# One piece of small VectorE work per turn, and TensorE's transposes four turns later, in an attention stage

### What does this kernel compute?

```python
def attention_part(x, Wp, bp, W1, b1, W2, b2):          # x: 16 images of 48 x 48 tokens, 96 channels
    x = x + (pos @ Wp + bp)[None]
    xf = x.reshape(16, 2304, 96)
    scores = jnp.einsum('bnd,bmd->bnm', xf, xf)
    attn = jax.nn.softmax(scores, axis=-1)
    out = jnp.einsum('bnm,bmd->bnd', attn, xf)
    out = jax.nn.relu(out @ W1 + b1) @ W2 + b2
    out = out.reshape(x.shape) + x                       # the residual
    mean = jnp.mean(out, axis=(1, 2, 3), keepdims=True)  # one mean and variance per image
    var = jnp.var(out, axis=(1, 2, 3), keepdims=True)
    return (out - mean) * jax.lax.rsqrt(var + EPS)

def recurrent_part(x, ...):
    xn = layernorm(x) * ln_g + ln_b                      # over the 96 channels of each token
    ...                                                  # four GRU scans over 2304 tokens, gates, projection
    return x + y

y = recurrent_part(attention_part(x, ...), ...)
```

### Which lines change?

VectorE's small work is cut into one piece per turn, the steps of a normalisation unit are moved apart, and three other constants change. `pre_part` is a new semaphore that orders each statistics piece behind its residual piece. The arithmetic and the number of instructions that compute are the same.

```diff
-AT_ADD_KEYS = 40
+AT_ADD_KEYS = 6
-AT_ROWS = (86, 14, 32, 50, 60)
+AT_ROWS = (86, 14, 32, 50, 61)
+AT_RESIDUAL = 9
-AT_XHAT = (21, 31, 41, 51, 61)
-FINISH = AT_XHAT[-1] + 6
-PROLOGUE = AT_ADD_VALUES[0]
+AT_XHAT = (20, 31, 42, 53, 64)
+XH_HI, XH_LO, X2, XH_T, XH_COPY = 4, 5, 6, 7, 8
+FINISH = AT_XHAT[-1] + XH_COPY + 2
+PROLOGUE = AT_ADD_KEYS
...
     def before_in_bank_1(self, i, first, tail):
-        events += [(AT_XHAT[u] + 3, "xhT_done", -1, u) for u in range(XU)]
+        events += [(AT_XHAT[u] + XH_T, "xhT_done", -1, u) for u in range(XU)]
...
# ScalarE
-                    if s == AT_XHAT[u] + 1:
+                    if s == AT_XHAT[u] + XH_HI:
                         t = xh_tiles(u)
                         act.wait_ge(sem("xhat_done"), b * XU + u + 1)
...
-                    if AT_QUERIES <= i < AT_QUERIES + NC:
-                        high_queries(n, i - AT_QUERIES)
+                    for c in range(NC):
+                        if i == AT_QUERIES + 2 * c:
+                            high_queries(n, c)
...
# VectorE
-            def residual(b, j):
+            def residual(b, j, i):
...
-                for i, t in enumerate(tiles(j)):
+                if i < n:
+                    t = tiles(j)[i]
                     last = dve.scalar_tensor_tensor(out=pre[:, t, :], in0=ps_2[:, i, 0:D], scalar=rden[:, i:i + 1],
                                                     in1=xp[:, t, :], op0=ALU.mult, op1=ALU.add)
-                last.then_inc(sem("pre_done"), 1)
+                    if i == n - 1:
+                        last.then_inc(sem("pre_done"), 1)
+                    else:
+                        last.then_inc(sem("pre_part"), 1)
...
+            def tail(b, j, m):
+
+                if AT_RESIDUAL <= m < AT_RESIDUAL + CT:
+                    residual(b, j, m - AT_RESIDUAL)
+                if AT_RESIDUAL < m <= AT_RESIDUAL + CT:
+                    token_stats(b, j, m - AT_RESIDUAL - 1)
+                if m == (AT_RESIDUAL + 3 if j == NC - 1 else AT_RESIDUAL + CT + 1):
+                    token_moments(b, j)
...
-                    if s == AT_XHAT[u]:
-                        if u == 0:
+                    if 0 <= s - AT_XHAT[u] < len(t):
+                        m = t[s - AT_XHAT[u]]
+                        if m == 0:
                             dve.wait_ge(sem("x2_free"), (b + 1) * 16)
-                        for m in t:
-                            last = dve.tensor_scalar(norm[:, m, :], pre[:, m, :], tok_mv[:, m, 0:1], rstd[:, m:m + 1],
-                                                     ALU.subtract, ALU.mult)
-                        last.then_inc(sem("xhat_done"), 1)
-                    elif s == AT_XHAT[u] + 2:
+                        last = dve.tensor_scalar(norm[:, m, :], pre[:, m, :], tok_mv[:, m, 0:1], rstd[:, m:m + 1],
+                                                 ALU.subtract, ALU.mult)
+                        if m == t[-1]:
+                            last.then_inc(sem("xhat_done"), 1)
+                    if s == AT_XHAT[u] + XH_LO:
...
-                    elif s == AT_XHAT[u] + 4:
+                    h = s - AT_XHAT[u] - XH_COPY
+                    if h in (0, 1):
...
-                        for h in range(2):
-                            last = dve.tensor_copy(xhT[:, w, h, :],
-                                                   ps_xh[0:D, h * XG * P:h * XG * P + len(t) * P].rearrange(
-                                                       "c (w t) -> c w t", t=WIN))
-                        last.then_inc(sem("xhT_done"), 1)
-                    elif s == AT_XHAT[u] + 5:
+                        last = dve.tensor_copy(xhT[:, w, h, :],
+                                               ps_xh[0:D, h * XG * P:h * XG * P + len(t) * P].rearrange(
+                                                   "c (w t) -> c w t", t=WIN))
+                        if h == 1:
+                            last.then_inc(sem("xhT_done"), 1)
+                    if s == AT_XHAT[u] + X2:
...
-                    if j and m == 9:
-                        residual(b, j - 1)
-                    elif j and m == 10:
-                        token_stats(b, j - 1)
-                    elif j and m == 11:
-                        token_moments(b, j - 1)
+                    if j:
+                        tail(b, j - 1, m)
...
-                if n is not None and AT_QUERIES < i <= AT_QUERIES + NC:
-                    low_keys(n, i - AT_QUERIES - 1)
+                for c in range(NC):
+                    if n is not None and i == AT_QUERIES + 2 * c + 1:
+                        low_keys(n, c)
...
# TensorE
-                    if s == AT_XHAT[u] + 3:
+                    if s == AT_XHAT[u] + XH_T:
                         pe.wait_ge(sem("xh_lo_done"), b * XU + u + 1)
                         bank_1_free(b + 1, s, False, tail)
```

More of the change, by code:

```diff
@@ L233, in before_in_bank_1, with images @@
         events += [(AT_XHAT[u] + 3, "xhT_done", -1, u) for u in range(XU)]
+        real = []
+        for at, name, image, k in events:
+            past = k < 0 or image < 0
+            if (first and past) or (tail and not past):
+                continue
+            real.append((at, name, image * NC + k + 1))
+        return max(e for e in real if e[0] < i)[1:]
+def images(engine, iteration):
+    for i in range(PROLOGUE, STEPS):
+        iteration(None, 0, i)
+    for i in range(STEPS):
+        iteration(0, 1, i)
+    with engine.Fori(1, B - 1) as b:
+        for i in range(STEPS):
+            iteration(b, b + 1, i)
+    for i in range(STEPS):
+        iteration(B - 1, None, i)
@@ new lines @@
+BANKS = 4
+STEPS = NC * NT
+KEYS = ((4, 5, 6, 7, 0, 8, 1, 9, 2, 10, 3, 11, 12, 13, 14, 15, 16, 17),
[4 rows of a table added]
+V_ORDER = (1, 0, 2, 3, 4)
+AT_VALUES = (78, 82, 86, STEPS + 1, STEPS + 12)
+AT_ADD_VALUES = (30, 48, 66, 84, STEPS + 11)
+AT_ADD_KEYS = 6
+AT_QUERIES = 57
+AT_FIRST_ROWS, AT_FIRST_HALVES = 62, 80
+AT_CHUNK_MAX = (85, 13, 31, 49, 57)
+AT_ROWS = (86, 14, 32, 50, 61)
+AT_BROADCAST = (1, 16, 37, 53, 70)
+AHEAD = 2
+AT_RESIDUAL = 9
+AT_MEAN, AT_VAR, AT_LN = 13, 16, 18
+AT_XHAT = (20, 31, 42, 53, 64)
@@ new lines, with __init__, tile, stores @@
+XH_HI, XH_LO, X2, XH_T, XH_COPY = 4, 5, 6, 7, 8
+FINISH = AT_XHAT[-1] + XH_COPY + 2
+PROLOGUE = AT_ADD_KEYS
+HIGH_ON_VECTOR = (None, None, None, 4, 2)
+SMALL = 7
+class Plan:
+    def __init__(self):
+        cells = [(j * NT + i, (m, j)) for j in range(NC) for i, m in enumerate(KEYS[j])]
+        self._tile = [tile for _, tile in cells]
+        self.step = {tile: g for g, tile in cells}
+        rows = [[] for _ in range(STEPS)]
+        for j in range(1, NC - 1):
+            part = [(t, c) for c in range(j, NC) for t in range(j * CT, (j + 1) * CT)]
+            for n, tile in enumerate(part):
+                rows[(j - 1) * NT + (n * 12 // len(part) if j == 1 else 2 + n * 10 // len(part))].append(tile)
+        for n, t in enumerate(range((NC - 1) * CT, NT)):
+            rows[(NC - 2) * NT + n].append((t, NC - 1))
+        for n, tile in enumerate((t, c) for c in range(NC - 1) for t in range(CT)):
+            rows[AT_FIRST_ROWS + n * 18 // 16].append(tile)
+        for t in range(CT):
+            rows[AT_FIRST_HALVES + t].append((t, NC - 1))
+        self._rows = rows
+        self.directs = sum(self.direct(g) for g in range(STEPS))
+        self.stored = STEPS - self.directs
+        self.direct_rank, self.stored_rank = {}, {}
+        for g in range(STEPS):
+            rank = self.direct_rank if self.direct(g) else self.stored_rank
+            rank[g] = len(rank)
+        self.stored_before = [sum(not self.direct(g) for g in range(j * NT)) for j in range(NC)]
+        self.high_rank, counts = {}, [0, 0]
+        for g in range(STEPS):
+            self.high_rank[g] = counts[self.high_on_scalar(g)]
+            counts[self.high_on_scalar(g)] += 1
+        self.highs_dve, self.highs_act = counts
+        self.last_use = [max(self.step[t, NC - 1] for t in range(c * CT, min(NT, (c + 1) * CT))) for c in range(NC)]
+        emitted, maxed, self._born = [], [], {}
+        for at in range(AT_FIRST_ROWS - STEPS, AT_FIRST_ROWS):
+            i = at % STEPS
+            following = [self._tile[at + AHEAD]] if 0 <= at + AHEAD < STEPS and self.direct(at + AHEAD) else []
+            emitted += following + rows[i]
+            for tile in rows[i]:
+                self._born[tile] = at
+        for at in range(AT_FIRST_ROWS - STEPS, AT_FIRST_ROWS + 2):
+            following = [self._tile[at + AHEAD]] if 0 <= at + AHEAD < STEPS and self.direct(at + AHEAD) else []
+            maxed += [tile for tile in rows[(at - 2) % STEPS] if self._born[tile] == at - 2] + following
+        self.order = {tile: k for k, tile in enumerate(emitted)}
+        self.max_rank = {tile: k for k, tile in enumerate(maxed)}
+        assert len(self.order) == len(self.max_rank) == STEPS
+        kept = [tile for tile in emitted if self.stores(tile)]
```

(87 more changed lines are left out.)

### Where does the old version spend its time?

The page is one execution under the profiler, slowest core; times in us unless marked ns, Lnnn a source line. Parts: engine busy times, 40 slices in busy tenths (PEclk is TensorE's granted clock), DMA queues, the critical chain, the costliest instruction groups (busy, mean ns, idle before and its releaser), DMA issues.

```text
span 8541.4 us, 284396 instructions
## 1 busy us (share of the span) xinstructions
PE 7061.7 (83%) x106306; PEld 5535.2 (65%) x106306; DVE 5992.0 (70%) x22162; ACT 5037.3 (59%) x17252; POOL 1924.5 (23%) x1708
## 2 busy tenths in 40 slices
PE   8888888888888885777777777777888898888988
PEld 5555555555555554666666666666777777777777
DVE  5666666666676764666666666666888888888887
ACT  6666666666666663555555555555555555565555
POOL 5655655655665660000000000000000000000000
PEclk9888888888888885555555555555555555555555
DMA  0111111111111111000000000000111111111111
GB/s 22 18 17 17 21 17 17 17 17 17 17 17 17 17 17 26 17 17 17 16 16 17 17 17 16 15 17 23 56 52 54 55 55 55 53 53 55 55 55 54
DMA packets 481061, 245.16 MB, mean 29 GB/s; under 512 B 317407, under 2 KB 451423, under 8 KB 479169
## 3 DMA queue, kind: packets, MB, share of 16 engines
q1 hardware_dynamic: 480804, 242.66, 12.5%
HBM read 143.48 MB, written 99.09 MB: 28 GB/s over the span
## 4 chain that ended last, share of the span: by engine, by line
PE 40%; ACT 10%; DVE 9%; issue 2%; DMA 0%; ACTq 0%; DVEq 0%
PE ps_rz L1260 10%; PE ps_rz L1264 7%; PE ps_rz L1262 6%; DVE new L1179 4%; DVE h_hi L1181 4%; ACT z L1116 4%; ACT cand L1121 3%; PE ps_g L1283 3%; PE ps_ns L1260 3%; PE ps_ns L1262 3%; PE ps_ns L1264 3%; PE ps_g L1302 2%; ACT zc L1118 2%; PE ps_rz L1248 1%; PE ps_rz L1250 1%
## 5 line engine op out<-in xcount | busy, mean ns | idle before, releaser
L1260 PE MATMUL ps_rz<-h_hi,wh_hi 97*128 97x16 f16 x18432 | 1586.3, 177 | 995.6 <-DVE h_hi L1181 937.9
L1260 PEld LDWEIGHTS ps_rz<-h_hi,wh_hi 97*128 97x128 f16 x18432 | 1215.8, 104 | 1571.1 <-DVE h_hi L1181 1555.7
L1262 PE MATMUL ps_rz<-h_hi,wh_lo 97*128 97x16 f16 x18432 | 1539.1, 174 | 0.0
L1103 ACT ACTIVATE hist<-state 96x64 f32<-96x64 f32 x2304 | 736.1, 319 | 1064.8 <-DVE state L1183 1064.8
L1262 PEld LDWEIGHTS ps_rz<-h_hi,wh_lo 97*128 97x128 f16 x18432 | 1242.5, 105 | 0.0
L1168 DVE TENSOR_TENSOR t<-ps_ns,r 96x64 f32<-96x64 f32 x2304 | 508.7, 221 | 1020.6 <-ACT r L1113 1020.6
L1264 PE MATMUL ps_rz<-h_lo,wh_hi 96*128 96x16 f16 x18432 | 1215.7, 176 | 0.0
L1260 PE MATMUL ps_ns<-h_hi,wh_hi 97*128 97x16 f16 x9216 | 1047.6, 174 | 0.0
L1262 PE MATMUL ps_ns<-h_hi,wh_lo 97*128 97x16 f16 x9216 | 1047.4, 174 | 0.0
L588 DVE TENSOR_REDUCE part_max<-ps_s 128x1 f32<-128x512 f32 x512 | 353.8, 691 | 846.5 <-PE ps_s L782 844.5
L414 POOL TENSOR_TENSOR p_lo<-kept_full,p_hi 128x512 fp32r<-128x512 f32 x640 | 825.2, 1301 | 469.6 <-ACT p_hi L487 293.1
(11 more groups left out here) (166 smaller groups left out, 19731.6 us busy)
## 6 DMA issues: line engine op xcount, KB each, us to landing
state_scratch<-hist SPq DMA_DIRECT2D x288, 192.0 KB, 2.1
xw<-xhat_scratch SPq DMA_DIRECT2D x288, 96.0 KB, 2.0
h_fw<-state_scratch SPq DMA_DIRECT2D x144, 192.0 KB, 2.9
h_rv<-state_scratch SPq DMA_DIRECT2D x144, 192.0 KB, 2.8
xT<-in_xT SPq DMA_DIRECT2D x16, 864.0 KB, 15.7
x_raw<-in_x SPq DMA_DIRECT2D x16, 864.0 KB, 5.5
x_scratch<-norm SPq DMA_DIRECT2D x16, 864.0 KB, 4.7
xhat_scratch<-xhT SPq DMA_DIRECT2D x16, 864.0 KB, 14.9
```

The source lines that it names most:

```text
L1103: act.activation(hist[c][:, f, :, :, j], state[c][:, :].rearrange("d (k b) -> d k b", k=DK), ACT.Copy).then_inc(sem(f"hist_done{c}"), 1)
L1260: pe.matmul(out, wh_hi[:, w, :], h_hi[c][:, cols], start=(g == 2 and k == 0), stop=False, skip_group_check=True)
L1262: pe.matmul(out, wh_lo[:, w, :], h_hi[c][:, cols], start=False, stop=False, skip_group_check=True)
```

### What were the times without the change?

| what | value |
|---|---|
| median of 3 executions | 8569.81 us (8558.06 to 8570.66) |
| the profiled execution: its own time | 8543.23 us |
| its span in the profile | 8541.4 us |
| PE, busy share of the span | 83% |
| DVE, ACT, POOL, busy share | 70%, 59%, 23% |

### What happened to the run time?

New time over old: 0.9926, so faster.

| | kernel before | changed kernel |
|---|---|---|
| median of 15 executions each | 8557.66 us (8527.10 to 8570.66) | 8492.08 us (8450.93 to 8529.90) |
| ratio to the kernel before | | 0.9926, 95% interval 0.9910 to 0.9942 |
| the profiled execution, span | 8541.4 us | 8512.2 us |

The change takes 65.6 us off the medians. Nearly all of it is in the attention stage: `img_mv` is written once per image, its first start is at 270.1 us in both, and its sixteenth at 3213.2 us before and at 3187.3 us after, 26 of the 29 us.

The account below looks back on a forecast made before the run. TensorE was taken as nearest its limit in the attention stage, so only its gaps could yield time. Minus 85, minus 30, plus 35 and plus 10 us sum to minus 70 us: 8500 us, between 8445 and 8560.

Parts of the forecast that it names:

- no work is added or removed: Whole kernel: the change was said to leave the amount of work as it was, so this got no term.
- time can be won only from TensorE's gaps: Attention stage: TensorE, nearest its limit, has 13% of gaps, about 400 us, the only time to win.
- The transposes' wait: Attention stage: TensorE's 92.4 us wait for `xh_lo` should all but vanish with two turns between them, minus 85 us.
- The bank waits: Attention turns 39, 50, 61: TensorE waits for VectorE's second copy, 0.7 us for each of 48 times, plus 35 us.
- Even VectorE work: Attention stage: without 2 us bunches VectorE hands over maxima and differences evenly; a fifth of the `p_lo` wait, minus 30 us.
- GpSimd's wait for the residual: Attention stage: GpSimd's `add_values` now waits for a residual piece of the same turn, plus 10 us.

### Why the time was forecast and the reasons were not

The forecast was 8500 us, 70 us less than the 8570 us measured until then; the change brought 65.6 us (8557.66 to 8492.08 us, ratio 0.9926, 0.9910 to 0.9942). That the number came out was luck: one large gain, of 1.4 to 1.7%, was missing from the sum, and what the sum did count came to a loss of 0.7 to 0.9% in place of a gain of 70 us.

**The main cause is a constant that the sum left out.** GpSimd adds the positions to the next image's keys in five pieces of 1.3 us. The kernel before does so in turns 40 to 48, the changed kernel in turns 6 to 14. With that constant alone changed (and the run-up to the first image starting with it), the kernel before took 8420.65 us in place of 8543.83 us, ratio 0.9857 (0.9842 to 0.9872). With that constant alone taken back, the changed kernel took 8619.75 us, ratio 1.0092 (1.0079 to 1.0106). So the move of the additions makes the kernel 1.4 to 1.7% faster (0.9926 over 1.0092 is 0.9835), and everything else in the change makes it 0.7 to 0.9% slower. The prediction wrote that no work is added or removed, which is so, and gave the moved additions no term; it did not ask what they ran beside.

**How it acts.** Turns 40 to 48 are short, 1.8 us each where the additions are away (from 1485.0 to 1499.2 us of that trace). GpSimd has a `p_lo` of 1.3 us in each and, in the kernel before, an addition of 1.3 us in every second, and runs without a break from 1542.2 to 1548.7 us of the trace. VectorE's `xh_lo`, whose two inputs both lie in SBUF, stands in that stretch for 4.33 us, against a median of 0.55 us; with the additions early it is 1.27 us there. TensorE's transposes wait for it, and `p_lo` is late too: from 1536 to 1564 us TensorE is busy for 19.75 of 28 us, 71%, for 84 products; with the additions early the same stretch takes 23 us. In turns 6 to 14 a turn is 2.2 us long even with the additions in it (the five start from 1406.5 to 1424.5 us), and no `xh_lo` stands there. The Trainium skill, "SBUF — State Buffer", section "Who interferes with whom", says that a VectorE instruction with two SBUF inputs contends with a GpSimd instruction that reads SBUF, and that the one which holds the shared ports shuts the other out; the 4.33 us agree with it.

**Most of the time came back as clock, not as waits.** The prediction said that time can be won only from TensorE's gaps, and counted each at its own length. With the additions alone moved, the stage from the first to the sixteenth image took 116.6 us less, and 99.3 us of that are shorter products, 17.3 us shorter gaps. Between 300 and 3100 us TensorE is idle for 339 us in the kernel before and for 344 us with the additions early, and yet it does 4.2% more products, since each is busy for 247.1 ns in place of 258.0 ns: the granted clock is 0.90 in place of 0.86. The page of the kernel before was also misread ahead of the change: it shows the clock at nine tenths in the first slice only and at eight tenths in the other slices of the attention stage, so there was clock to win. Its line, and that with the additions early:

```profile
PEclk9888888888888885555555555555555555555555
PEclk9889998988998975555555555555555555555555
```

In the changed kernel the move of the additions was worth 92.1 us over the same images, and there gaps had a larger part, 41.9 us beside 50.2 us of shorter products.

The clock has two levels, 2.4 and 1.2 GHz, and can fall behind a stretch with gaps, as ten-microsecond pieces of the kernel before show (PE busy, clock, DMA share, GB/s):

```profile
1600.00:1610.00 10.00, 9.74 (x50) 1.00 1.46 127
1610.00:1620.00 10.00, 6.45 (x46) 0.96 0.10 26
1620.00:1630.00 10.00, 9.71 (x27) 0.50 0.01 3
1630.00:1640.00 10.00, 9.04 (x21) 0.50 0.00 1
1640.00:1650.00 10.00, 10.00 (x36) 0.84 0.00 1
1650.00:1660.00 10.00, 10.00 (x46) 1.00 0.00 0
```

Behind 3.55 us of gaps, none of them over 1.4 us, stand 20 us at the lower level, where products of 512 columns start 0.43 us apart. Not every such stretch costs as much: from 1540 to 1560 us TensorE is busy for 11.75 of 20 us only, and the clock of these and the next ten microseconds is 0.88, 0.84 and 0.77. The Trainium skill, "TensorE: Matmul & The Clock Gate", Part 1, says that the clock follows how busy TensorE has lately been, between two levels only; the pieces from 1600 to 1640 us agree. The wide scatter of the changed kernel goes with the clock too: the execution of 8450.93 us had a mean clock of 0.644 over its span, that of 8529.90 us 0.636.

**The transposes' wait did go, but was worth less than its length.** The prediction had minus 85 us for it. The wait fell as said, from 92.4 to 16.5 us, minus 75.9 us. With the transposes and copies four turns later and nothing else changed, the kernel took 8499.74 us against 8537.59, minus 38 us (ratio 0.9963, 0.9950 to 0.9976), while the wait for `p_lo` rose from 152.7 to 172.2 us and 88.0 us of waits around the transposes' bank came up (53.4 us for the copies, 34.6 us for the first MLP product to be read). Moreover the wait was in part itself a result of the additions, by way of the long `xh_lo`: in the kernel before with these moved alone it is 64.2 us.

**The bank waits were seen, and sized at a third.** TensorE has to wait for VectorE's copies before it can write into the same bank again. The prediction had 0.7 us for each of 48 such waits, 35 us. The trace shows 45 waits and 117.3 us, 2.6 us each, up to 4.0 us. Before the longest kind of these waits, at 1551 to 1555 us of the trace, VectorE has the rest of the chunk's maximum (one instruction for four elements per partition took 1.18 us) and of its statistics ahead of the copies, where the prediction had put a maximum and a difference only. But starting the units two turns earlier, which leaves 40.7 us of these waits, took 8479.38 us (ratio to the kernel before 0.9941, 0.9927 to 0.9955, against 0.9926) and so won nothing that could be measured: the wait for `p_lo` rose to 160.0 us.

**Even VectorE work was not a gain.** The prediction had minus 30 us for a smoother `p_lo`, from VectorE's work in single pieces. That wait did fall by 44 us, but the normalisation in single pieces with its late transposes, alone, made the kernel slower, 8561.21 us against 8537.59 (ratio 1.0030, 1.0018 to 1.0043). The spread residual, statistics and keys with the early additions gave 0.9880 (0.9862 to 0.9898), not better than the additions alone, 0.9857. GpSimd's wait for the residual before it adds the positions to the values was put at 10 us; it is 2.0 us.

**What stays open.** The additions' effect was not split between the long `xh_lo` and the late `p_lo`. With these moved alone the transposes' wait for `xh_lo` falls by 28.2 us and that for `p_lo` by 8.2 us, which speaks for the first, but that TensorE's gaps beside the additions let its clock fall is argued from the traces and was not tested by itself. The 0.7 to 0.9% that the rest costs is split only coarsely. The normalisation's part costs 0.3% with the additions late (1.0030) and 0.5% with them early (0.9926 over 0.9880). The spread residual, statistics and keys cost 0.6% with them late (1.0092 over 1.0030) and 0.2%, within the noise, with them early (0.9880 over 0.9857). Why they cost it is open: the bank waits are the visible candidate, but the run that took most of them away was not faster. Nor is it settled why some gaps are followed by a stretch at half clock and others are not.

### What carries over to other kernels?

When a change moves several things, list everything that changed its turn, also on the engine that is far from busy, and ask what each runs beside in the old place and in the new: here a constant that looked like a detail of GpSimd outweighed the change's whole named purpose, and only one-constant runs showed it. Here extra work was cheap where the turns are long and no VectorE instruction with two SBUF inputs that TensorE waits for stands beside it. Look at the granted clock behind a gap as well as at the gap, and compare two kernels between the same two points of the work, busy and idle time apart, since equal idle time hid 4% more products in the same time here.

### What did the runs show of the hardware?

- A VectorE subtraction with both inputs in SBUF (128x384) took 0.55 us in the median and 4.34 us at the longest in the kernel before, and 4.33 us in the stretch shown, where GpSimd's two-input instructions of 1.3 us ran back to back beside it. Its lateness was charged to VectorE in the list of waits.
- Products of 512 columns started 0.24 us apart at the upper clock and 0.43 us apart behind a gap of 3.68 us, where the granted clock was 0.50 for 3 us.
- The same TensorE idle time in 2800 us (339 and 344 us) went with a mean clock of 0.86 in one kernel and 0.90 in another: the total of the gaps does not settle the clock.
